# The last weight block cut by columns into six pieces, with transposes in transpose mode and all stores on one queue

**Profiler page.** The page is one execution under the profiler, slowest core; times in us unless marked ns, Lnnn a source line. Parts: engine busy times, 40 slices in busy tenths (PEclk is TensorE's granted clock), DMA queues, the critical chain, the costliest instruction groups (busy, mean ns, idle before and its releaser), DMA issues.

```text
span 751.0 us, 6989 instructions
## 1 busy us (share of the span) xinstructions
PE 449.7 (60%) x3076; PEld 144.3 (19%) x3076; DVE 91.4 (12%) x254; ACT 38.0 (5%) x79; POOL 9.3 (1%) x21
## 2 busy tenths in 40 slices
PE   6699944444446455455487987544544565555557
PEld 5334200000002111111122342000000121111113
DVE  4756200000002000000006071000000020000000
ACT  2111100000000000000001020000000000000000
POOL 2100000000000000000001000000000000000000
PEclk9589967777777777777787999677777778778779
DMA  9999999999999999999999999999999999999996
GB/s 390 444 397 442 437 444 422 436 426 447 433 426 429 443 430 429 426 443 436 414 442 440 415 431 442 437 436 429 440 429 436 429 440 427 436 433 433 429 420 253
DMA packets 7496, 320.57 MB, mean 427 GB/s; under 512 B 1001, under 2 KB 1281, under 8 KB 1721
## 3 DMA queue, kind: packets, MB, share of 16 engines
q1 hardware_dynamic: 7397, 320.12, 98.8%
q10 hardware_dynamic: 84, 0.23, 0.1%
HBM read 319.86 MB, written 0.49 MB: 427 GB/s over the span
## 4 chain that ended last, share of the span: by engine, by line
DMA 59%; PE 35%; DVE 4%; ACT 1%; issue 1%; SPq 0%; DVEq 0%; ACTq 0%
DMA ring<-halves 59%; PE bank L501 11%; PE bank L473 10%; PE bank L391 4%; PE bank L400 2%; PE bank L408 1%; PE bank L300 1%; PE bank L457 1%; PE bank L525 1%; DVE conv_p L820 1%; PE bank L371 1%; PE bank L318 0%; DMA cst<-blurs 0%; DVE ring L692 0%; PE bank L362 0%
## 5 line engine op out<-in xcount | busy, mean ns | idle before, releaser
L473 PE MATMUL bank<-ring,stage 128*4 128x512 f32 x1024 | 142.2, 718 | 144.5 <-DMA ring<-halves 144.5
L501 PE MATMUL bank<-ring,wf_t 128*32 128x512 f32 x1024 | 146.9, 738 | 115.8 <-DMA ring<-halves 115.8
L501 PEld LDWEIGHTS bank<-ring,wf_t 128*32 128x32 f32 x1024 | 35.7, 132 | 215.2 <-DMA ring<-halves 118.5
L473 PEld LDWEIGHTS bank<-ring,stage 128*4 128x4 f32 x1024 | 27.1, 97 | 259.3 <-DMA ring<-halves 158.3
L300 PE MATMUL bank<-ident,area 128*128 128x128 f32 (+1 forms) x234 | 32.8, 287 | 14.3 <-ACT area L624 11.8
L905 DVE TENSOR_TENSOR image<-bank,image 128x32 f32 (+1 forms) x30 | 5.1, 194 | 273.8 <-PE bank L300 273.8
L870 DVE COPY wv_t<-bank 128x32 f32<-128x32 f32 x2 | 0.4, 191 | 292.4 <-PE bank L300 292.4
L300 PEld LDWEIGHTS bank<-ident,area 128*128 128x128 f32 (+1 forms) x234 | 28.5, 193 | 33.4 <-ACT area L624 25.4
L624 ACT COPY area<-bank 128x512 f32<-128x512 f32 x15 | 8.8, 585 | 279.5 <-PE bank L501 279.5
L391 PE MATMUL bank<-extra,area 128*64 128x512 f32 x64 | 18.9, 757 | 1.9 <-DVE area L779 1.9
L457 PE MATMUL bank<-extra,area 128*64 128x512 f32 x64 | 15.9, 653 | 1.9 <-DVE area L844 1.9
(11 more groups left out here) (197 smaller groups left out, 200.6 us busy)
## 6 DMA issues: line engine op xcount, KB each, us to landing
ring<-halves SPq DMA_DIRECT2D x5, 4096.0 KB, 22.4
extra<-ends SPq DMA_DIRECT2D x4, 4096.0 KB, 17.3
ring<-halves SPq DMA_DIRECT2D x1, 2048.0 KB, 26.1
ring<-halves SPq DMA_DIRECT2D x2, 1024.0 KB, 28.7
ring<-halves SPq DMA_DIRECT2D x33, 29.5
ring<-images SPq DMA_DIRECT2D x1, 512.0 KB, 3.6
area<-window_gains SPq DMA_DIRECT2D x1, 256.0 KB, 13.2
windows_last<-area SPq DMA_DIRECT2D x1, 256.0 KB, 2.0
```

Of the source, the lines that this page charges most:

```text
L473: m = mm(bank[0][32 * j:32 * j + 4, :], stage[:, k // 8, at:at + 4], w[:, j], start=False, stop=False)
L501: m = mm(bank[6 + g][32 * j:32 * j + 32, :], wf_t[:, h, :], w[:, j], start=(h == 0 and onto is None), stop=(h == GROUP - 1))
```

**Timings so far.**

| | before |
|---|---|
| time, median of 3 runs | 751.72 us (751.68 to 752.82) |
| profiled execution, time and span | 752.75 us, 751.0 us |
| moved over the span | 320.57 MB, 427 GB/s |
| load queue, share of 16 engines' span | 98.8% |
| TensorE matmuls busy | 449.7 us (60%) |
| VectorE, ScalarE busy | 91.4 us (12%), 38.0 us (5%) |
| chain of waits, by engine | DMA 59%, PE 35%, DVE 4% |

**Task.**

```python
xw = x.reshape(b, C, WN, WS, WN, WS).transpose(0, 2, 4, 3, 5, 1).reshape(b, NWIN, WD)   # 4 windows x 16384
wv = _heads(_ln(xw, wn_g, wn_b) @ Wv_w)                                                # 16384 x 1024
wf = jnp.einsum('...hnv,...hvd->...hnd', nds, wv)
wf = wf + _dwconv(wv, conv_w_w, conv_w_b, WN)
wf = _merge(wf) @ Wout_w                                                               # 1024 x 16384
wfeat = wfeat + wf
out = wfeat.reshape(b, WN, WN, WS, WS, C).transpose(0, 5, 1, 3, 2, 4).reshape(b, C, SZ, SZ)
return out + x
```

**Patch.** The last group is cut by columns (the first 384 of the 512 of each quadrant, then the other 128) and by slots into six pieces, which lie in a tensor of their own in this order and are loaded and awaited one by one. The first two pieces are computed around the transposes of the group next to the last. The wide part stays in bank 7 and is copied by ScalarE and stored by itself; the narrow part is summed in bank 6 and is copied by VectorE. The stores of the image rows move from ScalarE's queue to SyncE's. All transposes that go through the helper `turn`, in the loops too, are issued with `is_transpose=True`, and so are those of the image rows.

```diff
-LAST_CUTS = (0, 4, 6, 7, 8)
+WIDE = 384
+LAST_PIECES = ((0, WIDE, 0, 4), (0, WIDE, 4, 6), (0, WIDE, 6, 8), (WIDE, BANK, 0, 4), (WIDE, BANK, 4, 7), (WIDE, BANK, 7, 8))
+def piece_at(n):
+    at = sum(4 * (c1 - c0) * (h1 - h0) for c0, c1, h0, h1 in LAST_PIECES[:n])
+    c0, c1, h0, h1 = LAST_PIECES[n]
+    return at, at + 4 * (c1 - c0) * (h1 - h0)
...
             for n, landed in enumerate(last_landed):
-                lo, hi = LAST_CUTS[n], LAST_CUTS[n + 1]
-                sp.wait_ge(slots_used, used(1, S_VW) + t * TURN - HALF + hi)
-                sp.dma_start(ring[:, (HALF + lo) * SLOT:(HALF + hi) * SLOT],
-                             halves[2 * N_HALVES - 1][:, lo * SLOT:hi * SLOT]).then_inc(landed, 16)
-
+                lo, hi = piece_at(n)
+                sp.wait_ge(slots_used, used(1, S_VW) + t * TURN - HALF + (hi + SLOT - 1) // SLOT)
+                sp.dma_start(ring[:, HALF * SLOT + lo:HALF * SLOT + hi], last[:, lo:hi]).then_inc(landed, 16)
+
+            sp.wait_ge(rows_copied, 2)
+            for wy in range(2):
+                sp.dma_start(out[wy], out_rows[wy * WIN:wy * WIN + LAST, :]).then_inc(rows_stored, 16)
+            sp.wait_ge(wide_copied, 1)
+            sp.dma_start(windows_last[:, 0:WIDE], area[5][:, 0:WIDE]).then_inc(rows_stored, 16)
             sp.wait_ge(last_copied, 1)
-            sp.dma_start(windows_last, area[5][:, :]).then_inc(last_stored, 16)
+            sp.dma_start(windows_last[:, WIDE:BANK], area[5][:, WIDE:BANK]).then_inc(last_stored, 16)
             sp.wait_ge(last_stored, 16)
-            sp.wait_ge(rows_stored, 16 * 2)
+            sp.wait_ge(rows_stored, 16 * 3)
...
             def turn(dst, src, rows=P):
-                return mm(dst, src, ident[0:rows, 0:rows], start=True, stop=True)
+                return mm(dst, src, ident[0:rows, 0:rows], start=True, stop=True, is_transpose=True)
...
+            def last_piece(n):
+                c0, c1, h0, h1 = LAST_PIECES[n]
+                lo, hi = piece_at(n)
+                pe.wait_ge(last_landed[n], 16)
+                w = ring[:, HALF * SLOT + lo:HALF * SLOT + hi].rearrange("p (h j n) -> p h j n", j=4, n=c1 - c0)
+                for h in range(h0, h1):
+                    for j in range(4):
+                        dst = bank[6][32 * j:32 * j + 32, 0:c1 - c0] if c0 else bank[7][32 * j:32 * j + 32, c0:c1]
+                        m = mm(dst, wf_t[:, h, :], w[:, h - h0, j], start=(h == 0 and c0 == 0), stop=(h == HEADS - 1))
+                return m
+
             group(TURNS - 1, 0)
+            last_piece(0)
             turn_group(4 * TURNS - 1, 0)
+            last_piece(1)
             pe.wait_ge(group_added, added(1, 2 * TURNS - 1))
             for x8 in range(NX8):
-                m = mm(bank[x8 // 4][0:IMG, x8 % 4 * P:x8 % 4 * P + P], pixels[:, :, x8], ident, start=True, stop=True)
+                m = turn(bank[x8 // 4][0:IMG, x8 % 4 * P:x8 % 4 * P + P], pixels[:, :, x8])
                 if x8 % 4 == 3:
                     m.then_inc(rows_turned, 1)
             pe.wait_ge(residual_ready, 1)
             for s8 in range(4):
                 for j in range(4):
-                    mm(bank[7][32 * j:32 * j + 32, s8 * P:s8 * P + P], residual[:, s8, j, :], ident, start=(s8 == 0), stop=False)
-            group(TURNS - 1, 1, onto=residual)
+                    if s8 < 3:
+                        mm(bank[7][32 * j:32 * j + 32, s8 * P:s8 * P + P], residual[:, s8, j, :], ident, start=False, stop=False)
+                    else:
+                        mm(bank[6][32 * j:32 * j + 32, 0:P], residual[:, s8, j, :], ident, start=True, stop=False)
+            last_piece(2).then_inc(wide_ready, 1)
+            last_piece(3)
+            last_piece(4)
+            last_piece(5).then_inc(narrow_ready, 1)
...
-            act.wait_ge(rows_copied, 2)
-            for wy in range(2):
-                act.dma_start(out[wy],
-                              out_rows[wy * WIN:wy * WIN + LAST, :]).then_inc(rows_stored, 16)
+            act.wait_ge(wide_ready, 1)
+            sc.copy(area[5][:, 0:WIDE], bank[7][:, 0:WIDE]).then_inc(wide_copied, 1)
...
-            dve.wait_ge(slots_used, used(1, PER_LAYER))
-            v.tensor_copy(area[5][:, :], bank[7][:, :]).then_inc(last_copied, 1)
+            dve.wait_ge(narrow_ready, 1)
+            v.tensor_copy(area[5][:, WIDE:BANK], bank[6][:, 0:BANK - WIDE]).then_inc(last_copied, 1)
```

More of the change, by code:

```diff
@@ L56 @@
 assert TURNS * TURN == N_VW == N_OUTW and HALF == GROUP and S_VW == TURN + 2 * QUARTER
-LAST_CUTS = (0, 4, 6, 7, 8)
+WIDE = 384
[4 more added lines that the diff above has]
+    return at, at + 4 * (c1 - c0) * (h1 - h0)
+assert piece_at(len(LAST_PIECES) - 1)[1] == HALF * SLOT
 CONST = {}
@@ L104, in constants, with build @@
     return c
-def build(nc, images, blurs, const, const_low, window_gains, small, l2w, ends, halves, out, windows_last):
+def build(nc, images, blurs, const, const_low, window_gains, small, l2w, ends, halves, last, out, windows_last):
     with ExitStack() as ctx:
@@ L171, in build @@
         slots_used = sem("slots_used")
-        last_landed = [sem(f"last_landed{n}") for n in range(len(LAST_CUTS) - 1)]
+        last_landed = [sem(f"last_landed{n}") for n in range(len(LAST_PIECES))]
+        wide_ready, narrow_ready, wide_copied = sem("wide_ready"), sem("narrow_ready"), sem("wide_copied")
         last_stored = sem("last_stored")
@@ L492, in _, with group @@
                 pe.wait_ge(wf_ready, L + 1)
-                def group(i, g, onto=None):
+                def group(i, g):
                     for h in range(GROUP):
-                        if onto is None and h == 0:
+                        if h == 0:
                             half_there(L, i + TURNS, g)
-                        elif onto is not None and h in LAST_CUTS:
-                            pe.wait_ge(last_landed[LAST_CUTS.index(h)], 16)
                         w = slot_of(S_OUTW + g * GROUP + h).rearrange("p (j n) -> p j n", j=4)
@@ L501, in group @@
                             m = mm(bank[6 + g][32 * j:32 * j + 32, :], wf_t[:, h, :], w[:, j],
-                                   start=(h == 0 and onto is None), stop=(h == GROUP - 1))
+                                   start=(h == 0), stop=(h == GROUP - 1))
                         m.then_inc(slots_used, 1)
@@ L960 @@
         rest += [in_tiles(out_w[:, at:at + SLOT], HALF) for at in range(0, WD, SLOT)]
-    ends, halves = dram("ends", np.concatenate(first)), dram("halves", np.concatenate(rest))
+    tail = out_w[:, WD - SLOT:].reshape(HEADS, P, 4, BANK)
+    last = dram("last", np.concatenate([tail[h0:h1, :, :, c0:c1].transpose(1, 0, 2, 3).reshape(P, -1) for c0, c1, h0, h1 in LAST_PIECES], 1))
+    ends, halves = dram("ends", np.concatenate(first)), dram("halves", np.concatenate(rest)[:-1])
     l2w = np.concatenate([arr(f"L2_conv_{k}").transpose(1, 2, 3, 0).reshape(C, 9 * C) for k in ("w1", "w2")]
@@ L972 @@
     windows_last = nc.dram_tensor("windows_last", (P, WIN * C), F32, kind="ExternalOutput").ap()
-    build(nc, images, blurs, const, const_low, window_gains, small, l2, ends, halves, out, windows_last)
+    build(nc, images, blurs, const, const_low, window_gains, small, l2, ends, halves, last, out, windows_last)
     r = run_bass_kernel_spmd(nc, [arrays], core_ids=[0]).results[0]
```

**Estimate beforehand.** The weight stream bounds nearly the whole span, TensorE the tail: from 735.60, 9.86 to 11.52 us of work, end taken as 746.0, then copy 0.25 and store 2.3; span near 748.6, time 749.3 us, range 748.3 to 751.2.

**Effect.** The kernel needs nearly the same time, 0.29% less.

The time falls from 752.25 us (median of 15 runs, 751.68 to 752.90) to 749.78 us (median of 15 runs, 749.59 to 751.73): a ratio of 0.9971, 95% interval 0.9964 to 0.9978, which is 2.5 us by the medians. The profiled execution took 749.65 us, with a span of 747.8 us.

The account below looks back on a forecast made before the run.

Parts of the forecast that it names:

- The stream of loads is left alone, and shorter transposes in the loops buy nothing.: In the loops: the bytes of the weight stream stay the same and TensorE waits for the next half anyway; gain nothing.
- Between the end of the loads, 745.0 us, and its own end, 747.87, TensorE is the limit: In the tail: TensorE's work from 735.60 on sums to 9.86 to 11.52 us, ending at 745.5 to 747.1.
- the last loads hold it a little: At TensorE's end: its finish taken as 746.0 us within 745.5 to 747.1, because of the last loads.
- The transposes halve.: In the tail: transposes of 1.17 and 2.14 us fall to 1.65 if transpose mode needs one pass, else stay 3.31.
- a halving that fails: Case in which the tail's transposes stay at 3.31 us; that alone gives about 750.4 us; no chance of its own.
- Pieces 0 and 1 fill the two gaps around the transposes.: On TensorE in the tail: gaps of 0.66 us for the copy and 0.4 for the addition are filled.
- The copy falls from 0.69 to about 0.25 us.: Behind TensorE's end: the copy shrinks to about 0.25 us, an estimate for a quarter of the columns.
- The last store falls from 2.39 to about 2.3 us.: At the span's end: the last store, from issue to end, carries a quarter of the bytes and takes about 2.3 us.
- The way to no gain: Rival: late smaller loads and stores queued behind them move the last store back, 751.5 us; within 0.2% had chance 0.2.

**Why the prediction was right, and which step of it missed.**

The forecast was 749.3 us in a range of 748.3 to 751.2; measured were 749.78 us, 2.5 us under the 752.25 of before (ratio 0.9971, 0.9964 to 0.9978). The main cause is the cut by columns: it leaves less work behind the last load. With everything of the change but that cut, the kernel took 751.25 us. In the profiled executions of that kernel and of the changed one the last load lets TensorE go on at the same time, 745.06 and 745.07 us of the span; then follow 1.11 us of products, 0.69 of copy and 2.39 of store for a whole slot and 512 columns, and 0.47, 0.29 and 1.91 us for one slot's last 128 columns. The difference is 1.5 us, and so is that of the medians (by the ratios to the kernel before, 0.9988 and 0.9971, it is 0.17% or 1.3 us).

Step by step:

- *The stream of loads is left alone, and shorter transposes in the loops buy nothing.* Right. TensorE's busy time fell by 15 us over the span, the loads stayed at 99% of their queue, and with transpose mode alone the kernel before took 752.00 us (ratio 0.9994, 0.9985 to 1.0002).
- *Between the end of the loads, 745.0 us, and its own end, 747.87, TensorE is the limit, so that what it saves comes off the end.* This step missed. It was read from one execution in which TensorE was later than in any other profiled: the 64 instructions of the group next to the last took 10.01 us there, as the granted clock rose late in them, and 8.43 to 9.34 us in the seven profiles of the changed kernel and the experiments. The last load landed at 745.3 us in it, 1.5 us before the products that needed it; with the clock of the others, 0 to 0.8 us of this would be left (an estimate from those durations). With transpose mode alone TensorE reached the last slot early, waited 1.50 us for it, and the gain was 0.4 us. In the changed kernel it waits 0.77 and 0.78 us for the last pieces. With 1 MB less to load, the changed kernel took 747.86 us, 1.9 less. So the loads hold the end now. TensorE's own work was summed rightly: 9.86 us were forecast from the end of the group next to the last on, and with 1 MB less, where no load holds it, TensorE took 9.88. But it began at 733.70 us there, not at 735.60. The prediction reckoned with the loads as a small thing ("the last loads hold it a little") and put 1.87 of its 2.4 us down to TensorE's earlier end, made of halved transposes and filled gaps.
- *The transposes halve.* Right in themselves: 1.17 and 2.14 us became 0.66 and 1.09, with half the instructions. The Trainium skill, "TensorE: Matmul & The Clock Gate", section "Terms", states transpose mode as 4 times faster for FP32; these rows show a factor of 1.8 to 2. Issued as ordinary matmuls again, they cost the changed kernel 0.6 us by the median (750.37) and nothing by the ratio (0.9971), not the 1.55 us by which they are longer. The prediction's 750.4 us for a halving that fails is near that median, but by a loss of 1.1 us at TensorE's end, which the ratio does not show.
- *Pieces 0 and 1 fill the two gaps around the transposes.* They do, but no gain shows from it: with these pieces moved behind the transposes the kernel took 749.93 us (ratio 0.9966, 0.9954 to 0.9979).
- *The copy falls from 0.69 to about 0.25 us.* Measured 0.29.
- *The last store falls from 2.39 to about 2.3 us.* Mis-sized: 1.91. From issue to landing the store takes 2.0 us with 256 KB and 1.6 with 64 KB, so most of it is no matter of bytes. The Trainium skill, "DMA: Bandwidth & Descriptors", section "Anatomy of one DMA — SWDGE (gpsimd) path", states a fixed cost of about 2.0 us for one DMA on GpSimd's path. This store goes by SyncE's queue, and with 64 KB it took less than that in all.
- *The way to no gain: smaller loads land late, and stores behind them in the same queue push the last store back.* It did not come: the last load, 256 KB, landed at the same 745.0 us as the last of 1 MB in the kernel without the cut, and the last store became shorter.

Two things were missing in the sum, then: that the last piece itself is smaller (products of 1.11 us behind the last load became 0.47), and 0.4 us of the store. Two things were too large in it, the transposes and the gaps. The two errors nearly cancel, and so the gain came out, 2.4 us forecast and 2.5 measured, in part by luck. The 0.5 us between the times themselves is the base: the gain was taken off 751.72 us, the median of three runs, while fifteen runs gave 752.25.

What stays: the remaining gain, about 0.8 us by the median without the cut (751.25 against 752.06 us, ratio 0.9988, 0.9979 to 0.9997), belongs to the early start of the first two pieces, transpose mode and the single queue for all stores together. How it divides was not settled: taken from the changed kernel, the first costs 0.15 us, the second 0 to 0.6, and the third 0.4 us (750.19, ratio 0.9977, 0.9967 to 0.9986), all within the scatter. One comparison points to the queue: with transpose mode alone TensorE waits for its last slot already, so an earlier start has little to give, and yet the kernel with early start and single queue besides took 751.25 us for 752.00, and its last load let TensorE go on at 745.06 us for 745.78. That is argued from one profile of each; the intervals overlap. The cut by columns alone, without the other three, was not tried.

**What to carry to other kernels.**

In a kernel bound by its loads, the end is the last load plus what must follow it: price that stretch (the products of the last piece, its copy, its store) by itself, and cut the last piece along the output, so that product, copy and store all shrink with it. Ahead of that, see how late the loads really are: an engine that shows no wait before a change may be only a microsecond short of one, and what is saved on it beyond that microsecond turns into the wait. One profile can mislead here, as the engine's own lateness differs between executions (by up to 1.6 us in this case).

**What the runs showed of the hardware.**

- A store of 128 rows of 512 bytes ended the span 1.91 to 1.98 us after its issue in the kernels that had it, one of 128 rows of 2 KB 2.37 to 2.39 us: a quarter of the bytes saved 0.4 to 0.5 us of it.
- A float32 transpose in transpose mode is one instruction and one load of the stationary operand, an ordinary one two; the instructions last nearly the same (272 ns, against 275 to 280, at a granted clock of 1.00), so a series takes about half the time (1.09 us for 2.14, 0.66 for 1.17).
- The loads do not end sharply: in the changed kernel the DMA share is 0.99 at 741 to 742 us, 0.70 in each of the next two microseconds and 0.33 in the one before the last piece lets TensorE go on. In the kernel before, the three microseconds from 742 on moved 320, 156 and 98 GB/s, against 427 over the span, so about the last 0.6 MB came slower than the rest.
- The engine that waits for a load can be let go some time after the transfers have ended in the windows: with transpose mode alone nothing moved after 745.0 us, and the last load let TensorE go on at 745.78.
- The same 64 instructions took from 8.43 to 10.01 us in eight profiles. The granted clock was 0.50 (1.2 GHz) when they began, after about 8 us or more in which TensorE waited for loads, and rose to 1.00 (2.4 GHz) on the way, at 728 us in the changed kernel and at 731 us in the kernel before.
